# Sources of a graph kernel stored inside the edges' rows and fetched with them

## The edit

A row of `edge_rows` has 132 bf16 (264 bytes) and not 100. Its last 64 bytes hold the 16 fp32 features of the edge's source, which `keep_h` stores there; `h_rows` and `hb` are gone. One indirect DMA a tile fetches both. It waits for both things that the two fetches waited for. The table's rows are made in edge order, each of the eight parts of it one eighth of the edges, and a block is stored only once the part that it lies in has been written.

```diff
-        edge_rows = dram("edge_rows", (E + G, ROW), BF16)
-        h_rows = dram("h_rows", (NBLK * HBLK, F), F32)
+        edge_rows = dram("edge_rows", (E + G, WORDS), F32)
...
+        def sources(b, j, n):
+
+            return blk_f[:, b, j:j + n, H0 // 2:WORDS]
...
             def keep_h(n):
 
                 sp.wait_ge(h_got[n % HST], 16 * G * (n // HST + 1))
-                sp.dma_start(h_rows[n * HBLK:(n + 1) * HBLK, :].rearrange("(p j) f -> p (j f)", p=P),
-                             h_stage[:, n % HST, :, :].rearrange("p j f -> p (j f)")).then_inc(h_out[n % HST], 16)
+                first, past = n * HBLK, min((n + 1) * HBLK, E)
+                for c in range(first * PREP // E, (past - 1) * PREP // E + 1):
+                    sp.wait_ge(rows_out[c % 2], 16 * (c // 2 + 1))
+                with nc.allow_non_contiguous_dma(reason="the 16 numbers of a source at the end of each edge's row"):
+                    sp.dma_start(edge_rows[first:past, H0 // 2:WORDS].rearrange("(p j) f -> p j f", j=G),
+                                 h_stage[0:(past - first) // G, n % HST, :, :]).then_inc(h_out[n % HST], 16)
...
-            def fetch(t, b, index, rows):
+            def fetch(t, b, index, past):
 
                 ge(pool, rows_turned, t - 2)
-                pool.nop(nofuse=True)
-                pool.indirect_dma_start(blk[:, b, :, :].rearrange("p g r -> p (g r)"), None, edge_rows,
-                                        bass.IndirectOffsetOnAxis(ap=index, axis=0)).then_inc(blk_in[b], 16)
                 ge(pool, slot_scored, PAIRS * (t - 2))
                 pool.nop(nofuse=True)
-                pool.indirect_dma_start(hb[:, b, :, :].rearrange("p g f -> p (g f)"), None, h_rows[0:rows, :],
-                                        bass.IndirectOffsetOnAxis(ap=index, axis=0)).then_inc(h_in[b], 16)
+                pool.indirect_dma_start(blk_f[:, b, :, :].rearrange("p g r -> p (g r)"), None, edge_rows[0:past, :],
+                                        bass.IndirectOffsetOnAxis(ap=index, axis=0)).then_inc(blk_in[b], 16)
 
             def fetch_early(t):
 
                 if t < NBLK:
                     pool.wait_ge(h_out[t % HST], 16 * (t // HST + 1))
-                fetch(t, t % 3, est_i[:, t:t + 1], HBLK * (t + 1 if t < NBLK else NBLK))
+                fetch(t, t % 3, est_i[:, t:t + 1], HBLK * (t + 1) if t < NBLK - 1 else E + G)
...
-            ef_v = ef.rearrange("(p c e) f -> p c (e f)", p=PP, c=PREP)
-            rows_v = edge_rows[0:E, :].rearrange("(p c e) r -> p c (e r)", p=PP, c=PREP)
+            ef_v = ef.rearrange("(c p e) f -> p c (e f)", p=PP, c=PREP)
+            rows_v = edge_rows[0:E, :].rearrange("(c p e) r -> p c (e r)", p=PP, c=PREP)
...
+            dve.memset(rows_f[:, :, :, H0 // 2:WORDS], 0.0).then_inc(pre_fill, 1)
...
-                dve.tensor_tensor(em[:, b, 2 * q:2 * q + 2, :, :, :].rearrange("p j i a o -> p (j i) (a o)"),
-                                  quad[:, 2 * q % 4:2 * q % 4 + 2, :].rearrange("p j (i c) -> p (j i) c", i=F),
-                                  hb[:, b, 2 * q:2 * q + 2, :].rearrange("p j i -> p (j i)").unsqueeze(2).to_broadcast([P, 2 * F, 2 * F]),
+                dve.tensor_tensor(em[:, b, 2 * q:2 * q + 2, :, :, :].rearrange("p j i a o -> p j i (a o)"),
+                                  quad[:, 2 * q % 4:2 * q % 4 + 2, :].rearrange("p j (i c) -> p j i c", i=F),
+                                  sources(b, 2 * q, 2).unsqueeze(3).to_broadcast([P, 2, F, 2 * F]),
                                   ALU.mult).then_inc(slot_scored, 1)
```

More of the change, by code:

```diff
@@ L35 @@
 S = T * P
-ROW = 100
+ROW = 132
+H0 = 100
+WORDS = ROW // 2
 KROWS = 100
@@ L131, in program @@
         resid = sb("resid", [PP, PC, F], F32, setup)
-        rows = sb("rows", [PP, 2, PC, ROW], BF16, setup)
+        rows_f = sb("rows_f", [PP, 2, PC, WORDS], F32, setup)
+        rows = rows_f[:, :, :, :].bitcast(BF16)
         node_id = sb("node_id", [P, NT], F32, setup)
-        pads = sb("pads", [P, 512], F32, setup)
+        pads = sb("pads", [P, G * WORDS], F32, setup)
         pad_end = sb("pad_end", [1, 8], F32, setup)
@@ L171, in program @@
         kst = sb("kst", [1, STEPS], F32, tables)
-        kcmp = sb("kcmp", [1, STEPS, NT], F32, tables)
         kwin = sb("kwin", [1, STEPS], F32, tables)
@@ L183, in program @@
         er = sb("er", [P, 2, RC, EU * P], I32, tables)
+        compare = ExitStack()
+        kcmp = sb("kcmp", [1, STEPS, NT], F32, compare)
+        compare.close()
         eh = sb("eh", [P, RC, EU * P], I32, tables)
@@ L190, in program @@
         level1 = ExitStack()
-        blk = sb("blk", [P, 3, G, ROW], BF16, level1)
+        blk_f = sb("blk_f", [P, 3, G, WORDS], F32, level1)
+        blk = blk_f[:, :, :, :].bitcast(BF16)
         eft = sb("eft", [KROWS, 3, G, P], BF16, level1)
-        hb = sb("hb", [P, 3, G, F], F32, level1)
         em = sb("em", [P, 3, G, F, 2, F], F32, level1)
@@ L287, in program @@
         blk_in = [sem(f"blk_in{i}") for i in range(3)]
-        h_in = [sem(f"h_in{i}") for i in range(3)]
         spill_out = [sem(f"spill_out{i}") for i in range(3)]
@@ L353, in _ @@
             sp.dma_start(edge_rows[E:E + G, :].rearrange("(a e) r -> a (e r)", a=1),
-                         pads[0:1, 0:G * ROW // 2].bitcast(BF16)).then_inc(x_out, 16)
+                         pads[0:1, 0:G * WORDS]).then_inc(x_out, 16)
             def keep_h(n):
                 sp.wait_ge(h_got[n % HST], 16 * G * (n // HST + 1))
-                sp.dma_start(h_rows[n * HBLK:(n + 1) * HBLK, :].rearrange("(p j) f -> p (j f)", p=P),
-                             h_stage[:, n % HST, :, :].rearrange("p j f -> p (j f)")).then_inc(h_out[n % HST], 16)
+                first, past = n * HBLK, min((n + 1) * HBLK, E)
[4 more added lines that the diff above has]
+                                 h_stage[0:(past - first) // G, n % HST, :, :]).then_inc(h_out[n % HST], 16)
                 if n % HCH == HCH - 1 and n // HCH + 2 < NBLK // HCH:
@@ L576, in fetch_early @@
                     pool.wait_ge(h_out[t % HST], 16 * (t // HST + 1))
-                fetch(t, t % 3, est_i[:, t:t + 1], HBLK * (t + 1 if t < NBLK else NBLK))
+                fetch(t, t % 3, est_i[:, t:t + 1], HBLK * (t + 1) if t < NBLK - 1 else E + G)
             def fetch_late(t, b, i):
                 pool.wait_ge(blk_in[b], 16 * i)
-                pool.wait_ge(h_in[b], 16 * i)
                 pool.nop(nofuse=True)
@@ L586, in fetch_late @@
                 pool.nop(nofuse=True)
-                fetch(t, b, estc[:, b:b + 1], HBLK * NBLK)
+                fetch(t, b, estc[:, b:b + 1], E + G)
             fetch_early(0)
@@ L600, in _ @@
             pool.wait_ge(blk_in[0], 16 * n3 + 16)
-            pool.wait_ge(h_in[0], 16 * n3 + 16)
             pool.nop(nofuse=True)
@@ L863, in _ @@
                 act.dma_start(ef_in[:, c, :, :].rearrange("p e f -> p (e f)"), ef_v[:, c]).then_inc(ef_ld[c], 16)
-            act.wait_ge(pre_fill, 2)
+            act.wait_ge(pre_fill, 3)
             def raise_rows(c):
@@ L878, in raise_rows @@
                 act.wait_ge(rows_done, c + 1)
-                act.dma_start(rows_v[:, c], rows[:, b, :, :].rearrange("p e r -> p (e r)")).then_inc(rows_out[b], 16)
+                act.dma_start(rows_v[:, c], rows_f[:, b, :, :].rearrange("p e r -> p (e r)")).then_inc(rows_out[b], 16)
             for c in range(5):
@@ L1243, in raise_empty @@
             def raise_empty(t, b, i):
-                dve.wait_ge(h_in[b], 16 * (i + 1))
+                dve.wait_ge(blk_in[b], 16 * (i + 1))
                 dve.nop(nofuse=True)
-                dve.tensor_tensor(hb[:, b, :, :], hb[:, b, :, :],
+                dve.tensor_tensor(sources(b, 0, G), sources(b, 0, G),
                                   gate[:, bass.ds(t * G, G)].unsqueeze(2).to_broadcast([P, G, F]), ALU.max).then_inc(h_ready, 1)
```

## The computation

```python
w_m = (efeat @ W_msg + b_msg).reshape(E, in_f, -1)
w_a = (efeat @ W_attn + b_attn).reshape(E, in_f, -1)
h_src = feat[src][:, :, None]
e1 = w_m * h_src
e2 = w_a * h_src
seg_max = jax.ops.segment_max(e2, dst, num_segments=N)
ex = jnp.exp(e2 - seg_max[dst])
denom = jax.ops.segment_sum(ex, dst, num_segments=N)
attn = ex / denom[dst]
ft = jax.ops.segment_sum(e1 * attn, dst, num_segments=N)
return ft.sum(axis=1)
```

## Baseline

| what | before |
|---|---|
| time, median of 3 runs | 3069.2 us (3060.82 to 3077.64) |
| the profiled execution, its time and its span | 3073.37 us, 3071.5 us |
| busy PE, DVE, ACT, POOL | 2025.2, 2398.6, 753.9, 1268.9 us |
| indirect fetches of `hb` before the last gather | 97, first at 287.3 us, last at 1597.0 us |
| store of a block to `h_rows`, issue to landing | 2.4 us median (1.5 to 14.3) |
| the same between 1390 and 1600 us | 1.5 us median |
| fetch of `blk`, issue to landing | 3.3 us median |

### Its profile

One profiled execution on the slowest core, in us unless ns is written; L12 is line 12 of the kernel. 1 busy time (PEld: TensorE's weight loads), 2 busy tenths in 40 slices (PEclk: granted clock), 3 DMA queues, 4 the chain that ended last, 5 costly groups with the idle time before them and its releaser, 6 DMA issues.

```text
span 3071.5 us, 33031 instructions
## 1 busy us (share of the span) xinstructions
PE 2025.2 (66%) x6500; PEld 807.8 (26%) x6501; DVE 2398.6 (78%) x4772; ACT 753.9 (25%) x1167; POOL 1268.9 (41%) x1129
## 2 busy tenths in 40 slices
PE   0002878787787877776668840366628888787798
PEld 0001333333333333332233310122202222222233
DVE  3644889798898988887669969988999999787800
ACT  2130323333233323322223310133410111111212
POOL 4867777777777777776663300000000000000000
PEclk9999999999999999998889985699969999899987
DMA  3332222222222222221111110266610000000000
GB/s 125 134 114 89 49 57 66 53 61 62 61 55 60 61 62 61 53 62 46 45 48 58 61 78 0 88 187 183 188 54 4 1 1 0 0 0 0 0 1 3
DMA packets 112494, 178.88 MB, mean 58 GB/s; under 512 B 44388, under 2 KB 70068, under 8 KB 111276
## 3 DMA queue, kind: packets, MB, share of 16 engines
q1 hardware_dynamic: 69000, 110.08, 10.9%
q0 software_dynamic: 38608, 41.67, 7.1%
q10 hardware_dynamic: 4832, 26.60, 2.1%
HBM read 107.19 MB, written 71.76 MB: 58 GB/s over the span
## 4 chain that ended last, share of the span: by engine, by line
POOL 29%; PE 28%; issue 20%; DVE 11%; DMA 8%; DVEq 2%; ACT 1%; SPq 1%; POOLq 0%; ACTq 0%
POOL h_stage L521 22%; PE quad L783 14%; DMA md<-group_sums 4%; PE bank L684 3%; PE quad L821 3%; POOL blk L566 2%; POOL hb L570 2%; DVE mt L1305 2%; PE bank L751 2%; DMA blk<-edge_rows,est_i 2%; DVE em L1233 2%; PE quad L779 1%; PE quad L784 1%; POOL srow L526 1%; DMA h_stage<-in_x,src_ring 1%
## 5 line engine op out<-in xcount | busy, mean ns | idle before, releaser
L684 PE MATMUL bank<-em,identf 128*128 128x512 f32 x1776 | 933.0, 629 | 89.7 <-ACT spb L927 88.2
L521 POOL DMA_INDIRECT h_stage<-in_x,src_ring x784 | 885.4, 1129 | 238.9 <-issue 236.5
L1233 DVE TENSOR_TENSOR em<-quad,hb 128x1024 f32<-128x1024 f32 x444 | 527.7, 1218 | 214.7 <-PE quad L674 131.3
L783 PE MATMUL quad<-hot_key,hot_lo 128*128 128x500 bf16 x1260 | 459.7, 397 | 32.6 <-DVE hot_key L1403 1.0
L1403 DVE TENSOR_SCALAR hot_key<-iota_key,key_s 128x500 bf16<-128x500 f16 x1260 | 432.2, 343 | 0.0
L684 PEld LDWEIGHTS bank<-em,identf 128*128 128x128 f32 x1776 | 326.1, 199 | 359.0 <-issue 277.4
L1402 DVE TENSOR_SCALAR hot_lo<-iota_lo,lo_s 128x128 bf16<-128x128 f16 x1260 | 310.7, 247 | 74.2 <-PE quad L783 73.6
L674 PE MATMUL quad<-wst,eft 100*128 100x512 bf16 x888 | 277.1, 418 | 31.7 <-DVE em L1233 31.3
L1241 DVE TENSOR_TENSOR em<-em 128x1024 f32<-128x1024 f32 x222 | 270.4, 1218 | 0.0
L1278 DVE TENSOR_TENSOR em<-em,spb 128x1024 f32<-128x1024 f32 x222 | 261.2, 1218 | 0.0
L916 ACT ACTIVATE em<-em 128x1024 f32<-128x1024 f32 x222 | 229.5, 1053 | 129.0 <-DVE em L1278 123.2
(11 more groups left out here) (266 smaller groups left out, 1930.3 us busy)
## 6 DMA issues: line engine op xcount, KB each, us to landing
md<-group_sums SPq DMA_DIRECT2D x136, 384.0 KB, 3.0
group_sums<-spb SPq DMA_DIRECT2D x111, 384.0 KB
edge_rows<-rows ACTq DMA_DIRECT2D x8, 2441.4 KB
h_stage<-in_x,src_ring POOLq DMA_INDIRECT x784, 2.4
h_rows<-h_stage SPq DMA_DIRECT2D x98, 64.0 KB, 2.4
ef_in<-in_edge_attr ACTq DMA_DIRECT2D x8, 781.2 KB
fence<-fence_d SPq DMA_DIRECT2D x1, 3840.2 KB, 11.3
blk<-edge_rows,est_i POOLq DMA_INDIRECT x97, 3.3
```

Source lines behind the costliest of these rows:

```text
L521: pool.indirect_dma_start(h_stage[:, k, j, :], None, x, bass.IndirectOffsetOnAxis(ap=src_ring[:, c % 2, n % HCH, j:j + 1], axis=0)).then_i ...
L684: mm = pe.matmul(bank[5][:, :], identf[:, :], em[:, b, j, :, :, :].rearrange("p i a o -> p (i a o)"), start=(j == 0), stop=(j == G - 1))
L783: pe.matmul(bank[b % 4][:, 0:CW], hot_lo[:, q, :], hot_key[:, q, :], start=False, stop=False).then_inc(hot_used, 1)
L1233: dve.tensor_tensor(em[:, b, 2 * q:2 * q + 2, :, :, :].rearrange("p j i a o -> p (j i) (a o)"), quad[:, 2 * q % 4:2 * q % 4 + 2, :].rearra ...
```

## A guess before measuring

The prediction took GpSimd's issuing to bound the long stretch of tiles with gathers, with VectorE the next limit. Its terms summed as 3069 - 139 + 15 + 45 + 5, so 2995 us, with a range of 2940 to 3050.

## On the chip

Change in run time: -1.1%.

The change makes the kernel a little faster: 3033.39 us, median of 4 runs (3031.54 to 3036.11), against 3068.86 us for the kernel before in the same comparison. The ratio is 0.9885 with a 95% interval from 0.9856 to 0.9913, so 1.2% less. The profiled execution has a span of 3034.3 us, 37.2 us less than before.

A forecast was written before the change was run, and what follows sets the result against it.

The forecast's parts named there:

- GpSimd sets the pace of the tiles with gathers: Long stretch of tiles with gathers: GpSimd's issuing binds at 13.9 us a tile; removing the sources' fetch saves 1.5 us each.
- The room above VectorE: Same stretch: 12.4 us a tile would be left, still above VectorE's 11.41, so nearly all the saving shortens the span.
- Where VectorE sets the pace nothing is won: Tiles behind the last gather: VectorE takes 11.41 us per tile, so the change gains nothing there.
- Small stores cost 45 us in the last 13 tiles with gathers: There the fetch waits for the store just before; 64-byte pieces land 3 to 4 us later, 45 us in all.
- -139 for the fetch: Long stretch: removing the sources' fetch, 112.0 us busy and 27.0 us of issue, shortens the span by about 139 us.
- +15 for tiles that run into VectorE: Long stretch: some 15 us of the saving is lost in tiles that then become limited by VectorE.
- The wider rows cost the setup 5 us at most: Setup: a third more row bytes are written under GpSimd's gathers, costing at most 5 us.
- The strongest way to the other side: Small stores landing over 12 us later cost 156 us, ending near 3100 us; slower by over 0.5% was given 0.09.

## Afterwards

### Why the prediction was right in its sign and wrong in its size

**The main cause of the outcome, -35.5 us of 3069.** I had predicted 2995 us, 74 less than before, and 3033.39 came out. One fetch instead of two for each tile takes 87 us out of the first 80 tiles. The setup before them gets 45 us longer, 33 of it by the wider row table's bytes (so much did the bytes alone cost the kernel before), for which I had allowed 5 us. Behind that lies the shape of the table's stores: each is one DMA of 125 partitions, under which the 16 DMA engines were busy a third of their time, five large packets at once, and moved 134 GB/s; as 112 and 13 partitions it was 353.

- **GpSimd sets the pace of the tiles with gathers, and dropping its second fetch brings nearly its own 1.5 us a tile.** Right as a mechanism, too high in size. From the fetch of tile 0 to that of tile 80, a tile went from 13.10 to 12.01 us, so 1.09 us and not 1.5. Of the 0.4 us that are missing, 0.3 are the 8 gathers that stay, which took 1.132 us each and not 1.098 (340 to 1320 us). Another 0.1 are fetches that waited for VectorE, 13.3 us in all and not 5.5. Why the gathers got longer was not isolated. It isn't the small pieces, since they took 1.130 us with all sources stored as 512-byte pieces. VectorE was busy 920 of these 980 us and not 844, but that the one follows from the other is not shown.
- **The room above VectorE.** The forecast divided the whole stretch into tiles of 13.9 us, which left 12.4, a full microsecond above VectorE's 11.41. That mean mixes two kinds: the tiles that only gathers bind took 13.10 us, the last 13 with gathers 17. For the first kind the forecast saving of 1.5 us would have left 11.6, hardly more than VectorE needs.
- **Where VectorE sets the pace nothing is won.** Right: 11.41 us a tile before and after.
- **Small stores cost 45 us in the last 13 tiles with gathers.** The mechanism was right, the size double: the wait went from 3.76 to 5.5 us, 1.75 us each and 23 us in all. The fetch that is gone pays for that there, and tiles 80 to 97 took just 1.7 us more. With all stores packed into 512-byte pieces these tiles took 23 us less than with only the setup's packed.
- **These terms together** were -139 for the fetch, +15 for tiles that run into VectorE and +45 for the stores, so -79 us. The trace has -87.2 + 1.7 = -85.5 us. That they agree so well is in part luck, since two errors cancel: with all stores packed the same tiles took 105 us less than before, not 124, and the small stores cost 23 us, not 45.
- **The wider rows cost the setup 5 us at most.** This step failed: the setup got 44.7 us longer. I had put down the 33% more bytes as something that runs beside GpSimd's gathers, and had not looked at what the setup waits for. From 80 to 200 us of the changed kernel its DMAs, mostly the loads and stores of the row table, moved 132 to 139 GB/s without a pause. Small transfers that the setup's chain needs land late while row parts are under way: one gather landed 27.3 us after its issue, two stores of 12.5 KB after 36 us. 6.4 MB at some 135 GB/s would be 47 us, an estimate from these rows. It was shown from both sides. With 6.4 MB more stored in the kernel before, the first tile's fetch moved from 286.1 to 319.2 us and the time from 3065.5 to 3099.4 us. With each row part of the changed kernel stored by two DMAs of 112 and 13 partitions, the same bytes cost nothing against the setup before: the fetch came at 284.1 us, and the time fell from 3033.4 to 2980.25 us (53 us by the times, 48 by the ratios to the kernel before in each comparison).
- **What else could have lengthened the setup.** The small stores did hold SyncE for some 80 us there, which looked like the cause. Packing them gave back 7.8 us of the setup and no time that can be told from the change's (3031.8 and 3033.4 us); putting small stores into the kernel before lengthened its setup by 6.2 us. If bytes and pieces simply add, they make 33.1 + 7.8 = 40.9 of the 44.7 us. The other 4 were not separated; the table's new order and the wait for its parts were not tried alone.
- **The strongest way to the other side, stores that land 12 us later among the tiles,** did not happen: GpSimd's whole wait for such a store was 5.5 us.

### What to carry to other kernels

Before calling added bytes free because they go by DMA beside the work, read the DMA share and the GB/s of that stretch, and then what the stretch waits for. Here a steady third of the engines' time at one constant rate was a few engines that were full, and not a pipe two thirds empty, and small transfers beside it landed late. Look at the partition count of the large DMAs: 112 + 13 partitions instead of 125 took the setup's whole loss away, some 50 us of the kernel. That cut was not tried on the kernel before, so it doesn't say what the wider rows are worth once both are cut. And when one instruction visibly blocks a queue, take it away before believing in it: 80 us of blocked SyncE were worth 8 us of setup.

### What the hardware showed that I had not expected

- While a DMA of 125 partitions was under way, 134 GB/s were moved at a DMA share of 0.36, with five large packets at a time; with the same rows as 112 and 13 it was 353 GB/s at 1.02.
- Issuing a DMA can itself take long. SyncE took 37.64 and 40.16 us for one store, behind earlier stores of 1024 pieces, of which one landed only 89.2 us after its issue. With the row parts cut to 112 and 13, the longest issue of the same stores was 0.92 us. It isn't only small pieces: with 6.4 MB more stored in the kernel before, ScalarE took 13.89 us to issue one store of 0.8 MB right behind a row part.
- 64-byte stores were mild among the tiles, where no row part is under way: their issue took 0.52 us and not 0.32, and the fetch that waits for one came 1.9 us later.
